# A layer-norm, random-feature and sine/cosine kernel: columns split earlier in each block, loads ahead of stores in the second block, side work reordered in the first and last blocks

### Which function is being tuned?

```python
def _rfs(xw, ab, AB, gs):
    dot_products = jnp.einsum('...d,rd->...r', xw, ab[:, None] * gs)
    correction = (0.5 * jnp.sum(xw * xw, axis=-1))[..., None] * (ab * ab)
    return 1.0 / math.sqrt(NUM_RFS) * AB * jnp.exp(dot_products - correction)

weights = _rfs(input_weights, ab, AB, proj_matrix)      # 512 x 512
feats = _rfs(x, ab, AB, proj_matrix)                    # x: 4 x 2048 x 512, float32
attn = jnp.einsum('bsr,or->bso', feats, weights)
x = layernorm(x + attn)
real = jnp.einsum('bti,io->bto', x, jnp.cos(theta + theta_noise))
imag = jnp.einsum('bti,io->bto', x, jnp.sin(phi + phi_noise))
out = layernorm(x + jnp.sqrt(real * real + imag * imag))
```

### What does the change do?

In the repeated blocks ScalarE rounds the next columns ahead of the squares of the first pair, VectorE splits them ahead of join U of the second pair, joins C11 of the first pair ahead of the feature split, and takes the statistics of the first finished tile after the last join; GpSimd prepares the first tile's scale before the second norm's. In the second block the loads of tokens and columns are issued ahead of the first block's stores, the mix that follows waits for one square at a time, and the sums T1 to T4 are rounded and split in another order. In the first block the first norm, the angle reductions and the cosines change places. In the last block ScalarE's and VectorE's work is reordered, GpSimd makes one of the two last sums of squares, and the last two tiles are written to `z` and no longer to `o_tile`. The diff leaves out the first block and the angles.

```diff
...
@@ -220,6 +221,7 @@
         JOIN_CREDIT = 3
         HALF_SUMS = ["S1", "S2", "S3", "S4"]
         QUARTER_SUMS = ["T1", "T4", "T3", "T2"]
+        SUMS_ORDER = ["T1", "T3", "T2", "T4"]
         def joins_done(b, p, order, *names):
 
             return 2 * JOINS * (b - PLAIN) + JOINS * p + JOIN_CREDIT + max(order.index(name) for name in names) + 1
@@ -298,7 +300,15 @@
                     fetch_norms(b + 3, 1 - slot)
 
             step(0, 0, True, first=True)
-            step(1, 1, True)
+
+            sp.wait_ge(y_made, C * 2)
+            sp.dma_start(x_tok[:, 1], x_blocks[3]).then_inc(x_loaded[1], 16)
+            sp.wait_ge(project_done, C * 4)
+            sp.dma_start(xT_raw[:, :, :], xT_blocks[3]).then_inc(xT_loaded, 16)
+            for j in range(C):
+                store_out(0, j)
+            store_norms(4, 0)
+            fetch_norms(4, 0)
             with sp.Fori(1, NB // 2 - 1) as pair:
                 for slot in range(2):
                     step(pair * 2 + slot, slot, True)
@@ -307,10 +317,10 @@
             store_out(NB - 1, 0)
             store_out(NB - 1, 1)
 
-            sp.wait_ge(out_made, C * NB - 1)
-            sp.dma_start(out_tiles[NB - 1][3], o_tile[:, 1, :]).then_inc(out_stored[1], 16)
-            sp.wait_ge(out_made, C * NB)
-            sp.dma_start(out_tiles[NB - 1][2], o_tile[:, 0, :]).then_inc(out_stored[0], 16)
+            sp.wait_ge(last_out_made, 1)
+            sp.dma_start(out_tiles[NB - 1][3], z[:, 1, :]).then_inc(out_stored[1], 16)
+            sp.wait_ge(last_out_made, 2)
+            sp.dma_start(out_tiles[NB - 1][2], z[:, 0, :]).then_inc(out_stored[0], 16)
             for k in range(2):
                 sp.wait_ge(out_stored[k], STORE_CREDIT + 16 * NB * C // 2)
 
...
@@ -423,8 +433,8 @@
 
             def step(b):
                 pair_sum(b - 1, 1)
+                scale1(b, 0)
                 pair_scale2(b - 1, 0)
-                scale1(b, 0)
                 scale1(b, 1)
                 pair_scale2(b - 1, 1)
                 scale1(b, 2)
@@ -434,8 +444,10 @@
 
             with pool.Fori(PLAIN, NB) as b:
                 step(b)
+
+            pool.wait_ge(square_done, 2 * C * NB + SQUARE_CREDIT - 2)
+            pool.tensor_tensor(parts[:, 1, 1, 0, :], parts[:, 1, 1, 0, :], parts[:, 1, 1, 1, :], ALU.add).then_inc(sum_made, 1)
             pair_scale2(NB - 1, 0)
-
             root2(NB - 1, 2, tile=3)
             root2(NB - 1, 3, tile=2)
 
...
@@ -584,13 +597,17 @@
 
                 def square(j, part):
                     use = 2 * j + part
+                    if j >= 2:
+
+                        act.wait_ge(out_made, 2 * (j - 2) + part + 1)
                     act.wait_ge(phase_done, 2 * C * b + use + 1)
                     nc.scalar.activation(parts[:, j // 2, j % 2, part, :], token_ps[use % 4][:, :],
                                          ACT.Square).then_inc(square_done, 1)
 
-                def round_sums(k):
+                def round_sums(name):
+                    k = QUARTER_SUMS.index(name)
                     both = slice(H * k, H * k + H)
-                    act.wait_ge(sums_made, 4)
+                    act.wait_ge(sums_made, SUMS_ORDER.index(name) + 1)
                     nc.scalar.activation(T_hi[:, both, :], plain_T_lo[:, both, :], ACT.Copy).then_inc(sums_hi_made, 1)
 
                 square(0, 0)
@@ -598,20 +615,20 @@
                 sum_square(b + 3, 0, 1, 0)
                 sum_square(b + 3, 1, 1, 0)
                 square(0, 1)
+                round_sums("T1")
+                round_sums("T3")
+                square(1, 0)
                 sum_square(b + 3, 2, 1, 0)
                 sum_square(b + 3, 3, 1, 0)
-                square(1, 0)
-                round_sums(0)
-                round_sums(1)
                 square(1, 1)
-                round_sums(2)
-                round_sums(3)
+                round_sums("T2")
+                round_sums("T4")
+                square(2, 0)
                 act.wait_ge(xT_loaded, 16 * (b + 3))
                 round_columns(0)
-                square(2, 0)
-                pair_roots(b, 0)
                 round_columns(1)
                 square(2, 1)
+                pair_roots(b, 0)
                 square(3, 0)
                 square(3, 1)
 
@@ -654,9 +671,9 @@
                     nc.scalar.activation(table_sink[:, :], ab[:, 0:1], function)
 
                 pair_roots(b - 1, 1)
+                norm1(0)
                 norm2(b - 1, 0)
                 norm2(b - 1, 1)
-                norm1(0)
                 if more:
                     load_table(ACT.Exp)
                     norm1(1)
@@ -680,24 +697,23 @@
                         act.wait_ge(x_loaded[slot], 16 * (pair + 2))
                         for j in range(C):
                             sum_square(b + 3, j, slot, 1 - slot)
-                    square_tile(0, 1)
-                    square_tile(0, 0)
-                    copy_first(1)
-                    if ahead:
                         act.wait_ge(xT_loaded, 16 * (b + 3))
                         round_columns(0)
                         round_columns(1)
+                    square_tile(0, 1)
+                    copy_first(1)
+                    square_tile(0, 0)
                     pair_roots(b, 0)
                     square_tile(1, 1)
                     square_tile(1, 0)
                     return
+                round_first(0)
                 norm1(1)
-                round_first(0)
+                round_second(0)
                 norm1(2)
-                round_second(0)
                 copy_first(0)
+                norm1(3)
                 round_half_sums(0)
-                norm1(3)
                 norm2(b - 1, 2)
                 norm2(b - 1, 3)
                 round_first(1)
...
@@ -943,12 +958,12 @@
 
             def step(b, more, behind_plain=False):
                 pe.wait_ge(F_made, C * (b + 1))
-                if behind_plain:
-                    pe.wait_ge(square_done, 2 * C * b + SQUARE_CREDIT)
-                else:
+                if not behind_plain:
                     pe.wait_ge(joined, joins_done(b - 1, 1, JOIN_ORDER, "U", "V", "W", "C22", "C11"))
                 if more:
                     for j in range(C):
+                        if behind_plain:
+                            pe.wait_ge(square_done, 2 * C * b + SQUARE_CREDIT - C + j + 1)
                         mix(b, j)
                     pe.wait_ge(xT_lo_made, C * (b + 2))
                     if not behind_plain:
...
@@ -1275,20 +1299,21 @@
                 first_stats2(3)
                 first_moments2(2)
                 first_moments2(3)
+
+                def split_sums(name):
+                    k = QUARTER_SUMS.index(name)
+                    both = slice(H * k, H * k + H)
+                    dve.wait_ge(sums_hi_made, SUMS_ORDER.index(name) + 1)
+                    lower(T_lo[:, both, :], plain_T_lo[:, both, :], T_hi[:, both, :]).then_inc(T_made, 1)
+
+                split_sums("T1")
+                split_sums("T3")
                 turn_norms(b + 3, 0)
-
-                def split_sums(k):
-                    both = slice(H * k, H * k + H)
-                    dve.wait_ge(sums_hi_made, k + 1)
-                    lower(T_lo[:, both, :], plain_T_lo[:, both, :], T_hi[:, both, :]).then_inc(T_made, 1)
-
-                split_sums(0)
                 first_norm2(2)
                 first_norm2(3)
-                split_sums(1)
-                split_sums(2)
+                split_sums("T2")
+                split_sums("T4")
                 split_columns(b + 2, 0)
-                split_sums(3)
                 split_columns(b + 2, 1)
                 pair_stats2(b, 0, 0)
 
@@ -1374,16 +1399,19 @@
                 pair_moments2(0)
                 stats1(b, 0)
                 stats1_made(b, 0)
+                if not more:
+                    moments1(0)
                 residual1(b, slot, 1)
-                moments1(0)
+                if more:
+                    moments1(0)
+                stats1(b, 1)
+                stats1_made(b, 1)
                 pair_residual2(b - 1, 1)
-                stats1(b, 1)
+                moments1(1)
                 pair_stats2(b - 1, 1, 0)
                 pair_stats2(b - 1, 1, 1)
-                stats1_made(b, 1)
                 pair_stats2_made(b - 1, 1)
                 residual1(b, slot, 2)
-                moments1(1)
                 pair_moments2(1)
                 stats1(b, 2)
                 stats1_made(b, 2)
@@ -1411,24 +1439,22 @@
                     join_c22(0)
                     join_w(0)
                     split_half_sums(1)
+                    join_c11(0)
                     split_feature_pair(C * (b + 2) + 3, 1)
-                    join_c11(0)
                     join_c21(0)
                     join_c12(0)
                     if ahead:
                         turn_norms(b + 3, 1 - slot)
+                        split_columns(b + 2, 0)
```

(59 more changed lines are left out.)

### Where does the old version spend its time?

How to read it: one execution, slowest core, us unless ns; L and a number is a source line. 1 busy time by engine, 2 the same in 40 slices (tenths; PEclk the granted TensorE clock), 3 DMA queues, 4 the chain that set the end, 5 groups by cost and what they waited for, 6 DMA issues and landing times. The chain is left out here.

```text
span 795.4 us, 10953 instructions
## 1 busy us (share of the span) xinstructions
PE 730.5 (92%) x3228; PEld 591.3 (74%) x3228; DVE 595.7 (75%) x965; ACT 491.2 (62%) x758; POOL 269.9 (34%) x463
## 2 busy tenths in 40 slices
PE   9989994999989989998998989899898989999982
PEld 7867873787868878786887878688787868878761
DVE  5887864678777868777787877868787786878665
ACT  6837536474847657484764748567474856746452
POOL 5871222505234240522424052241404224150514
PEclk9999998899999999999999999999999999999997
DMA  8751022221302212040321304032130403200001
GB/s 299 193 121 50 1 80 92 79 82 40 133 14 105 66 63 96 27 144 13 105 66 52 106 16 156 13 105 66 34 124 13 158 13 105 66 26 27 27 26 53
DMA packets 32753, 60.80 MB, mean 76 GB/s; under 512 B 3168, under 2 KB 3168, under 8 KB 32736
## 3 DMA queue, kind: packets, MB, share of 16 engines
q1 hardware_dynamic: 31584, 58.50, 21.9%
q0 software_dynamic: 1152, 2.10, 1.6%
HBM read 43.78 MB, written 16.81 MB: 76 GB/s over the span
## 5 line engine op out<-in xcount | busy, mean ns | idle before, releaser
L390 POOL TENSOR_TENSOR late<-late 128x1024 f32<-128x1024 f32 x29 | 70.5, 2432 | 364.9 <-ACT late L650 358.0
L786 PE MATMUL token_ps<-W_hi,F_hi 128*128 128x512 f32 x256 | 107.3, 419 | 35.5 <-DVE late L1353 23.9
L650 ACT ACTIVATE late<-late 128x1024 f32<-128x1024 f32 x56 | 56.4, 1051 | 119.8 <-DVE late L1363 118.7
L787 PE MATMUL token_ps<-W_lo,F_hi 128*128 128x512 f32 x256 | 105.4, 412 | 0.0
L788 PE MATMUL token_ps<-W_hi,F_lo 128*128 128x512 f32 x256 | 104.7, 409 | 0.0
L734 PE MATMUL project_ps<-xT_hi,gs_hi 128*128 128x512 f32 x248 | 100.1, 404 | 0.4 <-DVE expo L993 0.4
L736 PE MATMUL project_ps<-xT_hi,gs_lo 128*128 128x512 f32 x248 | 97.1, 392 | 0.0
L735 PE MATMUL project_ps<-xT_lo,gs_hi 128*128 128x512 f32 x248 | 96.8, 390 | 0.0
L786 PEld LDWEIGHTS token_ps<-W_hi,F_hi 128*128 128x128 f32 x256 | 51.0, 199 | 52.0 <-DVE late L1353 29.0
L1111 DVE TENSOR_TENSOR z<-token_ps,x_tok 128x512 f32<-128x512 f32 x64 | 44.1, 689 | 47.2 <-PE token_ps L788 43.1
L988 DVE TENSOR_TENSOR xT_lo<-plain_xT_lo,xT_hi 128x1024 fp32r<-128x1024 f32 x28 | 69.4, 2478 | 9.9 <-ACT xT_hi L518 9.9
(11 more groups left out here) (211 smaller groups left out, 1827.7 us busy)
## 6 DMA issues: line engine op xcount, KB each, us to landing
x_tok<-in_x SPq DMA_DIRECT2D x16, 1024.0 KB, 5.4
out_tokens<-o_tile SPq DMA_DIRECT2D x64, 256.0 KB, 2.1
plain_xT_lo<-in_xT SPq DMA_DIRECT2D x14, 1024.0 KB, 5.3
norm_bc<-token_norms SPq DMA_DIRECT2D x15, 256.0 KB, 3.1
plain_T_hi<-in_gsT SPq DMA_DIRECT2D x4, 256.0 KB, 4.4
z<-in_wT SPq DMA_DIRECT2D x4, 256.0 KB, 4.7
plain_T_lo<-in_xT SPq DMA_DIRECT2D x1, 1024.0 KB, 8.3
plain_T_hi<-in_theta SPq DMA_DIRECT2D x4, 256.0 KB, 6.8
```

What stands on the lines that cost most here:

```text
L390: pool.tensor_tensor(parts[:, p, :, 0, :], parts[:, p, :, 0, :], parts[:, p, :, 1, :], ALU.add).then_inc(sum_made, 2)
L650: nc.scalar.activation(parts[:, p, i, :, :], parts[:, p, i, :, :], ACT.Square).then_inc(square_done, 2)
L786: nc.tensor.matmul(o, F_hi[:, c, cols], W_hi[:, c, :], start=(c == 0), stop=False)
L787: nc.tensor.matmul(o, F_hi[:, c, cols], W_lo[:, c, :], start=False, stop=False)
```

### What were the times without the change?

| | |
|---|---|
| time, median of 3 runs | 798.05 us (797.22 to 798.23) |
| the profiled execution | 797.25 us, its span 795.4 us |
| TensorE matmul busy | 730.5 us (92%), 3228 instructions |
| VectorE busy | 595.7 us (75%) |
| ScalarE busy | 491.2 us (62%) |
| GpSimd busy | 269.9 us (34%) |
| mean granted TensorE clock | 0.969 |

### What happened to the run time?

Run time went down by 8.7%.

The changed kernel takes 728.16 us (median of 4 runs, 727.47 to 729.71) against 797.94 us for the kernel before: a ratio of 0.913, 95% interval 0.9112 to 0.9147. The profiled execution has a span of 725.7 us at a mean granted clock of 0.994 (before: 795.4 us at 0.969).

What follows compares the result with a forecast made beforehand. The prediction took TensorE to bound the kernel; savings of 24 and about 3, 3 to 5, 11, 15 and 3 us summed to some 60 us, taken as 58, giving 740 us, range 729 to 756.

Steps and rivals of the forecast that it cites:

- The direction: Whole kernel: the change makes it faster, chance 0.96; same 0.02, slower 0.02.
- 5.3 us of work that leaves the way: Repeated blocks: VectorE's two column splits, 2.11 and 3.16 us, move ahead of join U, more than the 2.0 us wait.
- The clock: Repeated blocks: without the gap ahead of the mix the granted clock stays up, 1.6 us in 7 of 12 blocks, 11 us.
- The long waits: Repeated blocks: 12 TensorE waits ahead of the next mix go, 24 us, and about 3 more for slower first matmuls.
- short waits: Repeated blocks, between the two pairs: joining C11 ahead of the feature split takes most of 13 waits, 3 to 5 us.
- The second block: Second block: loads ahead of stores remove TensorE's 11.6 us wait, 2 us of restart and 2 of low clock: 15 us.
- The term for start and end: Start and end of the kernel: 3 us, mostly by the last tiles no longer waiting for a stored buffer; a guess.
- The deduction of 2 us: Whole sum: some 60 us taken as 58, as some waits should pass to another releaser.
- The strongest way to the other side: Splits ahead of join U still meet GpSimd's additions, delaying every second join 3.2 us in 13 blocks: about 821 us.

### Why was the prediction wrong?

The main cause of the 69.8 us, and 39 us of it, is that the columns' rounding and splits stood beside GpSimd's additions in the repeated blocks and ahead of joins that TensorE waits for. There VectorE's splits (both inputs in SBUF) ran beside GpSimd's additions of 128x1024 elements and took 2.1 to 3.2 us instead of 1.2 us; the joins behind them came late, TensorE waited 2.0 us ahead of 12 mixes, and behind 7 of these waits the granted clock fell. With the columns' work alone put back into the changed kernel it took 787.1 us instead of 728.2 us; with it still put back, but GpSimd's additions for the first pair cut to one column, 728.4 us. Moved by itself into the kernel before, it gave 757.7 us instead of 796.9 us. (787.1 and 757.7 us are of one run each.) Put back it cost 59 us and not 39 us, as TensorE then waited 3.0 us and the clock fell behind 11 of the 12 waits.

The prediction was 740 us, 729 to 756 us; the measured 728.16 us lies below the range. The steps, in turn:

- The direction held, and the cause as far as it was named: the waits of TensorE ahead of the mix came from the splits in front of the joins, and all 12 went. I counted the splits as 5.3 us of work that leaves the way. The runs showed that more than half of this length was the neighbour's: in the old places, with GpSimd's additions cut short, each split took 1.22 us and no wait was left.
- The clock held. I took 1.6 us lost in 7 blocks, 11 us. The trace before has 7 steps of 47.16 us beside 4 of 45.55 us, which is 11.3 us, and after it the clock stays at 1.00 in the middle. The Trainium skill, "TensorE: Matmul & The Clock Gate", section "What's actually happening", knows two states, 1.2 and 2.4 GHz, and names activity as what lifts the lower one; the trace agrees, as the clock fell behind the pauses and stayed up without them.
- The long waits were sized right and the short ones too small. For the 12 long waits I had 24 + 3 = 27 us; they cost 12 x 2.31 = 27.7 us (a step with both kinds of wait and no low clock took 45.55 us, one with a short wait alone, the columns' work moved, 43.24 us). For the 13 short waits between the pairs I had 3 to 5 us; all 13 went, and at 0.56 us each (43.24 - 42.68 us) they cost 7.3 us. The wait row counts from the end of a matmul, which overlaps the next: 0.26 us between the pairs was 456.12 - 455.47 - 0.23 = 0.42 us from start to start, and 2.00 us ahead of a mix was 467.94 - 465.55 - 0.23 = 2.16 us; the first matmuls behind the pause, 0.34 and 0.24 us apart instead of 0.23 us, add the rest. That the join of C11 of the first pair, now ahead of the feature split, removed the short waits fits the trace, where that split ran directly ahead of the join, but no run tested it alone; with only the columns' work moved they stayed.
- The second block was close: 15 us forecast; measured 13.6 us to the mix and 2.7 us of the following step, 16.3 us. The reason given, that the loads stood behind the stores, explains 10.5 of the 19.5 us that the stretch from the mix of block 1 to that of block 3 lost: with the loads alone put back the kernel took 738.7 us, and TensorE waited 4.8 us and not 11.6 us for the squares. The rest is shared by the mix's waits for single squares, the order of ScalarE's work and the waits of one block step, and was not told apart.
- The term for start and end is the step that missed most against its size. The start gave nothing (the mix of block 1 began at 80.89 us, before at 80.65 us). For both I had put 3 us, called a guess, where the end alone gave 6.9 us. Two waits of TensorE in the last block (1.6 and 1.4 us) and the 2.73 us wait for the stored buffer were all in the trace before and add up to 5.7 us. With the last block's edits alone put back the kernel took 735.2 us.
- The deduction of 2 us, as some waits "should pass to another releaser", had no row behind it, and in the repeated blocks none did pass: the steps are 42.65 to 42.70 us, with no wait of TensorE between blocks 2 and 14.

Together, in this order (long waits, short waits, clock, second block, end): 27.7 + 7.3 + 11.3 + 16.3 + 6.9 = 69.5 us against 27 + 4 + 11 + 15 + 3 - 2 = 58 us. The long waits and the clock are the 39 us that the columns' work gave by itself. The miss lies in the short waits (3.3 us), the end (3.9 us), the deduction (2 us) and the second block (1.3 us).

The strongest way to the other side, splits that still meet GpSimd's additions ahead of join U, did not come about: the second had begun when the addition started at 461.93 us, and it ended at 462.16 us. That is close, but a longer split there would have cost little: the join of C11 ended 1.83 us before the mix began, and a split of 3.16 us would have been 1.9 us longer than one of 1.22 us (an estimate from these rows). With the splits behind the last join they were short as well, and the kernel took 728.2 us.

### What carries over to other kernels?

When one instruction takes two or three times what the same shape takes elsewhere, look what GpSimd does in that time before judging the order of the work: the cost may be the neighbour, and it moves with either of the two. For a gap in a pipelined engine, measure from start to start and count what the clock loses behind it; a pause listed as 2.0 us cost 2.3 us here and, in 7 of 12 cases, 1.6 us more, and one listed as 0.26 us cost 0.56 us. Every wait in a trace that the edit removes should be added up, at the ends too, and no discount be taken without a row that names the new releaser.

### What did the runs show of the hardware?

VectorE's splits, with two inputs in SBUF, and GpSimd's additions did not run side by side, in whichever order they came. When GpSimd was first, the split ended 1.08 us after the addition's end, nearly its whole ordinary 1.22 us, whether it took 2.11, 2.58, 3.16 or 3.17 us in all; when VectorE was first, GpSimd's addition took 3.23 us instead of 2.4 us, and a small one (one column of each of two tiles) 1.07 us instead of 0.20 us. Joins that take one input from PSUM were not held up: in the kernel after, the joins at 462.08 and 462.80 us took their usual 0.68 and 0.69 us beside the addition that began at 461.93 us. The Trainium skill says so in "SBUF — State Buffer", section "Who interferes with whom": an instruction of VectorE with two SBUF inputs contends with a GpSimd instruction that reads SBUF, and the one that comes second waits. The traces agree in both orders.

A pause of 2.2 us was enough for the granted clock to fall behind 7 of 12 waits of the kernel before. It did not fall at once: behind one such pause the first matmuls of the mix, from 513.50 us, started 0.23 to 0.35 us apart, and only then, from 514.66 us, eight of them 0.42 to 0.43 us apart, where the granted clock is 0.50 from 514.70 to 517.50 us, its lower level, 1.2 GHz. With the pause at 3.2 us, as in the changed kernel with only the columns' work put back, it fell behind 11 of 12. The pauses of 0.4 us between the pairs did not bring it down: with only the columns' work moved they stayed, and the granted clock was 1.00 from 200 to 600 us.
